# Cross attention of 16 heads: the row maxima as one even stream over the units

## The diff under test

The side work of the cross attention becomes one stream over all groups: two maxima in every unit (`RATE = 32 // 16`), six units ahead of where the next group's stream begins, so that 12 maxima of group 1 are made ahead of the first unit, behind the rows of group 0. A group's last two maxima fall into unit 9 of the group before it, and its rows stay at unit 12; from unit 10 on the maxima of the group after the next are made. The stream ends in unit 105, where it ended in unit 107. The number of maxima, rows and outputs is the same. The sliding window's attention, which shares the function, keeps its order.

```diff
+    RATE, LEAD = MU // UPG, 6
...
         def side_tasks(u):
 
             g, i = u // UPG + AHEAD, u % UPG
             if yat or u >= units:
                 return []
-            over = 4 if window else 12
+            if not window:
+                at = MU + RATE * (LEAD + u)
+                ended = at - 2 * RATE
+                return [("max", n // MU, n % MU) for n in range(at, min(at + RATE, MU * GR))] + (
+                    [("rows", ended // MU - 1, 0)] if ended % MU == 0 and MU < ended <= MU * GR else []) + [
+                    ("out", 0, t) for t in range(ST) if u == G * UPG + 12 + t]
+            over = 4
             mus = range(MU * min(i, over) // over, MU * min(i + 1, over) // over) if g < GR else []
-            rows_g = g - 1 if window else g
-            rows_due = AHEAD <= rows_g < GR and i == (1 if window else 12)
-            out = [t for t in range(ST) if u == ((G + 2) * UPG + t if window else G * UPG + 12 + t)]
-            return [("max", g, k) for k in mus] + ([("rows", rows_g, 0)] if rows_due else []) + [
+            rows_due = AHEAD <= g - 1 < GR and i == 1
+            out = [t for t in range(ST) if u == (G + 2) * UPG + t]
+            return [("max", g, k) for k in mus] + ([("rows", g - 1, 0)] if rows_due else []) + [
                 ("out", 0, t) for t in out]
 
         before = [] if yat else [("max", g, k) for g in range(AHEAD) for k in range(MU)] + [
             ("rows", g, 0) for g in range(AHEAD)]
+        if kind == "cross":
+            before += [("max", 1, k) for k in range(RATE * LEAD)]
         order = before + [task for u in range(units) for task in side_tasks(u)]
```

## What the kernel has to compute

```python
q = (query @ Wq + bq).reshape(b, -1, H, DK).transpose(0, 2, 1, 3)
k = (key @ Wk + bk).reshape(b, -1, H, DK).transpose(0, 2, 1, 3)
v = (value @ Wv + bv).reshape(b, -1, H, DK).transpose(0, 2, 1, 3)
scores = jnp.einsum('bhqd,bhkd->bhqk', q, k) / jnp.sqrt(jnp.float32(DK))
attn = jax.nn.softmax(scores, axis=-1)
x = jnp.einsum('bhqk,bhkd->bhqd', attn, v)
```

## Baseline

| what | before |
|---|---|
| time, median of three runs | 1498.08 us (1496.79 to 1498.58) |
| time of the profiled execution | 1496.66 us |
| its span in the profile | 1494.9 us |
| TensorE, VectorE, ScalarE, GpSimd busy | 1186.4, 938.7, 720.2, 447.4 us |
| first side maximum, first unit's scores, end of the last exponential | 295.2, 320.3, 533.0 us |
| 256 maxima (L817) | 157.8 us of VectorE |
| 128 exponentials (L755) | 127.5 us of ScalarE |

### Its profile

The page is one execution under the profiler, slowest core; times in us unless marked ns, Lnnn a source line. Parts: engine busy times, 40 slices in busy tenths (PEclk is TensorE's granted clock), DMA queues, the critical chain, the costliest instruction groups (busy, mean ns, idle before and its releaser), DMA issues. The chain is left out here.

```text
span 1494.9 us, 21396 instructions
## 1 busy us (share of the span) xinstructions
PE 1186.4 (79%) x7228; PEld 765.0 (51%) x7228; DVE 938.7 (63%) x1751; ACT 720.2 (48%) x990; POOL 447.4 (30%) x386
## 2 busy tenths in 40 slices
PE   5467775889999959788846499379999996199995
PEld 4300004712223239788846377355555543199995
DVE  6657775587887625476647575456777663455664
ACT  3299992426665734343312245344555342454551
POOL 2320000451121124412253424225555464520014
PEclk9666568969999987999977699779999998589998
DMA  4341701541210012433230630100000000542324
GB/s 129 105 106 47 157 0 35 179 75 33 63 33 1 2 32 86 135 109 99 71 131 29 169 74 15 57 1 1 1 1 1 1 1 3 166 142 96 114 89 145
DMA packets 94793, 102.21 MB, mean 68 GB/s; under 512 B 16097, under 2 KB 84594, under 8 KB 93922
## 3 DMA queue, kind: packets, MB, share of 16 engines
q1 hardware_dynamic: 85762, 81.93, 19.9%
q0 software_dynamic: 4752, 13.09, 2.5%
q10 hardware_dynamic: 4176, 5.82, 1.4%
HBM read 72.47 MB, written 28.21 MB: 67 GB/s over the span
## 5 line engine op out<-in xcount | busy, mean ns | idle before, releaser
L755 ACT ACTIVATE xaa_probs<-xaa_sc 128x1024 f32<-128x1024 f32 x128 | 127.5, 1022 | 101.0 <-PE xaa_sc L699 100.0
L817 DVE TENSOR_REDUCE xaa_mx<-xaa_side 128x1 f32<-128x512 f32 x256 | 157.8, 683 | 24.6 <-PE xaa_side L677 23.6
L1043 POOL TENSOR_TENSOR c_total<-c_total,c_probs 128x1024 f32<-128x1024 f32 x48 | 117.2, 2441 | 73.4 <-ACT c_probs L1172 72.2
L832 DVE SCALAR_TENSOR_TENSOR yaa_probs<-yaa_sc,yaa_lnb 128x1024 f32<-128x1024 f32 x64 | 78.0, 1224 | 55.0 <-ACT yaa_lnb L765 55.0
L1172 ACT ACTIVATE c_probs<-c_sc 128x1024 f32<-128x1024 f32 x64 | 65.6, 1024 | 95.5 <-PE c_sc L1101 95.1
L677 PE MATMUL xaa_side<-xa_kst,xa_qst 96*128 96x512 bf16 x256 | 101.3, 412 | 8.6 <-DVE xaa_mx L817 7.0
L699 PE MATMUL yaa_sc<-ya_qst,ya_kst 96*128 96x512 bf16 x128 | 59.1, 563 | 52.5 <-DVE yaa_probs L832 40.0
L1206 DVE TENSOR_REDUCE c_mx<-c_side 128x1 f32<-128x512 f32 x128 | 83.7, 687 | 22.1 <-PE c_side L1069 22.0
L699 PE MATMUL xaa_sc<-xa_qst,xa_kst 98*128 98x512 bf16 x256 | 91.6, 387 | 6.0 <-issue 4.0
L765 ACT ACTIVATE yaa_lnb<-yaa_lnb,yat_peak 128x1024 f32<-128x1024 f32 x64 | 73.5, 1148 | 2.1
L677 PEld LDWEIGHTS xaa_side<-xa_kst,xa_qst 96*128 96x128 bf16 x256 | 25.2, 99 | 94.4 <-DVE xaa_mx L817 82.0
(11 more groups left out here) (568 smaller groups left out, 3658.1 us busy)
## 6 DMA issues: line engine op xcount, KB each, us to landing
g_raw<-in_L_ffn_W SPq DMA_DIRECT2D x64, 256.0 KB, 3.4
f_raw<-in_L_ffn_w_gate SPq DMA_DIRECT2D x32, 128.0 KB, 2.3
f_raw<-in_L_ffn_w_up SPq DMA_DIRECT2D x32, 128.0 KB, 2.4
f_raw<-in_L_ffn_w_down SPq DMA_DIRECT2D x32, 128.0 KB, 2.5
xa_k_parts<-xap_kc SPq DMA_DIRECT2D x4, 768.0 KB, 3.7
xn<-f_sorted ACTq DMA_DIRECT2D x23, 130.0 KB, 2.2
f_sorted<-blank SPq DMA_DIRECT2D x1, 2944.0 KB, 12.5
g_rows<-g_sorted POOLq DMA_DIRECT2D x22, 130.0 KB, 2.6
```

What stands on the lines that cost most here:

```text
L755: nc.scalar.activation(probs[:, u % PR, 0:cols], sc[u % NS][:, 0:cols], ACT.Exp, scale=float(D) ** -0.5).then_inc(probs_ready, 1)
L817: ins = nc.vector.tensor_reduce(out=out[:, i // 2 % 4, i // 8, i % 2:i % 2 + 1], in_=ps[:, :], op=ALU.max, axis=AX.X)
L832: nc.vector.scalar_tensor_tensor(out=probs[:, u % PR, :], in0=sc[u % NS][:, :], scalar=3.0 + YAT_EPS, in1=lnb[:, u % 3, :], op0=ALU.add, o ...
L1043: nc.gpsimd.tensor_tensor(out, probs[:, (u - 1) % PR, :] if kt == 1 else out, probs[:, u % PR, :], ALU.add).then_inc(summed, 1)
```

## A guess before measuring

The stage was taken as bound in turns: VectorE in 12 units, the chain of scores and exponentials in four. Shorter groups give 20 us, maxima ahead cost about 4, net 16 to 18: 1481 us, within 1472 to 1491.

## Timing with the edit

Change in run time: -1.2%.

The kernel after takes 1479.19 us, median of four runs (1477.16 to 1480.77), against 1498.33 us of the kernel before timed on the same chip (1496.79 to 1500.02). The ratio is 0.9877 with a 95% interval of 0.9858 to 0.9896: faster by 19.1 us. The profiled execution took 1477.16 us, its span is 1475.4 us.

The account below looks back on a forecast made before the run.

Parts of the forecast that it names:

- VectorE sets the pace in the units with maxima: In the 12 units of a group that carry maxima, VectorE is the limit; TensorE's side loads wait 66.5 us for it.
- Spread over all units: Two maxima in each of 16 units: a group takes VectorE's 22.51 us plus about 1.3 us of waits, 23.8 us.
- The 12 maxima ahead of the first unit: Before the stage's first scores: 7.4 us of added VectorE work, about 4 us showing beside an existing 4.46 us wait.
- Shorter groups: Over the stream's 106 of 112 units: 3 us less per group, 6.6 groups, 20 us gained.
- Nearly all of the gain is on the path: At the stage's end: nearly all of the net 16 to 18 us shortens the kernel, as the next stage begins afterwards.
- The way to the other side: Rival: TensorE's 25.14 of 26.85 us is real occupancy, groups stay as long, 4 us lost, 1502 us; chance of slower 0.06.

## Looking back

### Why the prediction was right

The kernel got faster because VectorE's maxima, 32 a group, were moved from 12 of a group's 16 units into all 16, and the work of the three engines now overlaps in all units of a group. A group fell from 26.85 to 24.22 us, 2.63 us, with the same instructions and the same 22.4 us of VectorE's work. Of this the even pace alone gives 1.55 us: with two maxima in each unit but the transposes right behind the last maximum, as tight as before, a group took 25.30 us and the kernel 0.9919 of the time before (0.9895 to 0.9943). The two units between a group's last maximum and its transposes give the other 1.08 us. That slack alone gives almost nothing: with the old bursts of 12 units merely started four units earlier a group took 26.7 us and the kernel 1.0003 of the time before (0.9986 to 1.002). The wait at the transposes was gone there, but TensorE's loads waited for VectorE 11.1 us a group where it had been 10.9 us: while VectorE is the limit in most units and idle in the rest, a wait taken off TensorE in one place comes back in VectorE's units.

Point by point, as the prediction put it:

- VectorE sets the pace in the units with maxima. Shown: with each reduction reading half its columns, in the old order, a group fell from 26.85 to 24.88 us.
- Spread over all units, a group takes VectorE's 22.51 us and 1.3 us of waits, 23.8 us. It took 24.22 us, with 1.8 us in which VectorE did not work. The size was near, but the limit had changed, which the prediction did not see: away from the copy of the accumulator and the rows two units take 2.85 us, which is TensorE's eight matmuls 0.22 us apart and 1.00 us of the product with the values; with half-width reductions in the new order they still took 2.85 us and the group only came down to 23.64 us. TensorE's own matmuls make about 23.2 us of the 24.22 us, and VectorE adds the last 1.0 us where it copies the accumulator (0.75 us) and behind the rows (0.24 us).
- The 12 maxima ahead of the first unit show 4 us. They showed 3.3 us (first scores at 323.61 instead of 320.33 us); the rest of their 7.4 us fills the wait for the placed rows. The prediction's own numbers, 7.4 us of maxima and a wait of 4.46 us, would have made it 2.9 us; it put 4 us without giving a reason. Over kernels with none, 8, 10 and 12 maxima ahead, the first scores came 3.24, 4.13, 5.32 and 6.52 us behind the start of VectorE's last write of group 0's negated maxima: about 4 us of the maxima are free, and each further one costs 0.6 us.
- Shorter groups, 3 us each over 6.6 groups, give 20 us in all. From the first scores to the last copy of the accumulator the stage lost 20.6 us, but that the sum fits is in part luck: a group gained 2.63 us, which makes 17.4 us for 6.6 groups. The group in which the first sequence's output projection runs gained less than the others (33.48 to 31.23 us); its four projections now fall into units with maxima, though no run shows that this is the reason. The stretch that holds the last units with maxima gained more (24.30 to 20.03 us, copy to copy), because the stream runs ahead and more units are free there: VectorE's work in it fell from 16.43 to 10.27 us.
- Nearly all of the gain is on the path. The next stage starts 17.25 us earlier, which is 20.6 - 3.3. The time fell by 19.1 us. The other 2 us are not shown to come from the change: behind this stage the two profiles differ by 2.3 us with the same instructions, and over all six kernels profiled that part took 936.6 to 942.9 us.

The way to the other side, that TensorE was the true limit with 25.14 us of records against a group of 26.85 us, was wrong for the old order: with only VectorE's reductions halved a group lost 1.97 us. The 25.14 us came from a window of 27.00 us with 140 records; one group has 133, which cover 24.99 us, and they cover 23.39 us in the new order with halved reductions, because a matmul record lasts 0.38 us but the next can start after 0.22. TensorE is the next limit, as this rival had it, but the group could fall to 23.64 us and so at least 3.2 us below the old one, where 25.14 us left room for 1.7.

The Trainium skill, page "Perfetto Trace Analysis", section "Optimization Strategy", says that where the most-contended engine changes over time, interleaving those regimes may help; this case's trace agrees, with 26.85 us a group in alternation and 24.22 us interleaved.

### What to carry to other kernels

When an engine's side work comes in bursts, compare its work per period with the period, not its busy share in the burst: 22.5 us of work in 26.85 us, with one idle gap a period, was the whole room for this change. That room is an upper bound: 4.3 us were idle, 2.63 us were gained, and then the next engine, TensorE, set the pace. Pace and slack belong together: taking away a wait beside a burst gave 0.14 us a group, and beside an even stream 1.08 us. Work pulled ahead of a loop is free only up to the wait that is there already; here about 4 us were free, and each maximum beyond that delayed the first scores by its full 0.6 us.

### Of the hardware, not expected

- Matmul records of 512 bf16 columns last 0.38 us but start 0.22 us apart at a granted clock of 1.00, with a weight load before each; busy time of TensorE summed from its records (24.99 us for a group before, 23.65 us after, the same instructions) is therefore not the engine's own work alone.
- The clock dipped once inside a steady loop. In the kernel with the bursts four units earlier one of the otherwise equal groups took 28.19 instead of 26.70 us; its windows show the granted clock at 0.91 and then 0.70 over 8 us, with no other instructions in it than in its neighbours:

```profile
384.20:388.00 3.80, 2.48 (x14) 0.48 (x13) 3.76 (x9) 3.26 (x4) 0.92 (x1) 0.91 0.00 0
388.00:392.50 4.50, 4.50 (x25) 1.17 (x17) 2.89 (x5) 1.78 (x2) 3.51 (x4) 0.70 0.02 4
```

From 388.00 to 390.00 us it was 0.50, the lower of its two levels (1.2 of 2.4 GHz); from 391.00 us it was 1.00 again. TensorE had waited 1.32 us for VectorE up to 386.24 us. In the next group it waited the same 1.32 us up to 414.42 us, and the clock stayed at 1.00, so why it fell stays open. Group lengths above are taken from groups at a granted clock of 1.00.
